# Sums of a softmax taken from 16 columns of ones beside the values, and turned by VectorE in 32x32 blocks

### What does this kernel compute?

```python
Q, K, V = layernorm(x) @ Wq.T + bq, ctx @ Wk.T + bk, ctx @ Wv.T + bv     # split into 16 heads of 16
energy = einsum('bhqd,bhkd->bhqk', Q, K) / sqrt(16)
attn = softmax(energy, axis=-1)
x = x + einsum('bhqk,bhkd->bhqd', attn, V) @ Wo.T + bo
x = x + expert_of_each_token(layernorm(x))          # 8 experts, 256 -> 1024 -> 256, best expert by a router
```

### What does the change do?

Each head gets its own stationary block of 32 columns: 16 values and 16 ones. One matmul then gives 16 rows of weighted values and 16 equal rows of sums, and nothing accumulates; the products of `sum_probs` are left out. The results no longer have features on partitions in the order that the output projection needs: the two heads of a strip lie in different columns, in runs of 32 queries, so that a block of 32x32 holds one head's values and sums for 32 queries. DVE turns all 16 column blocks of the bank (128x512), which puts queries on partitions and a head's values and sums beside each other; it takes the reciprocal of one sum per head (128x16), multiplies the values by it (128x256, spread over 16 columns), and turns the result back in 32x32 blocks, which gives `oT` as before. ACT copies the values in one operation instead of two. The memsets of zeros and of `ones_pair` become one memset of ones.

```diff
-        v_pair = sb("v_pair", [P, 2, KC, STRIPS, PAIR * PAIR, HD])
+        v_ones = sb("v_ones", [P, 2, HEADS, 2, HD])
-        recips = sb("recips", [P, D])
+        turned = sb("turned", [P, HEADS, 2, HD])
+        recips = sb("recips", [P, HEADS])
+        weighed = sb("weighed", [P, HEADS, HD])
...
-                g.memset(v_pair[:], 0.0)
-                g.memset(ones_pair[:], 0.0)
+                g.memset(v_ones[:], 1.0)
...
-                for i in range(PAIR):
-                    g.memset(ones_pair[:, i, HD * (PAIR - 1 - i):HD * (PAIR - i)], 1.0)
-
...
-                strips = v_pair[:, b % 2].rearrange("p c j m d -> p (c j) m d")
-                for i in range(PAIR):
-                    ins = a.copy(strips[:, :, PAIR - i], V_BANK[:, 0:D].rearrange("p (r e d) -> p r e d", e=PAIR, d=HD)[:, :, i])
+                ins = a.copy(v_ones[:, b % 2, :, 0], V_BANK[:, 0:D].rearrange("p (h d) -> p h d", d=HD))
...
                 dve.wait_ge(sm["av_ready"], b + 1)
-                v.reciprocal(recips[:], U_BANK[:, D:2 * D]).then_inc(sm["recip_done"], 1)
+                v.transpose(turned[:].rearrange("p h m d -> p (h m d)"), U_BANK[:]).then_inc(sm["turned_done"], 1)
+                dve.wait_ge(sm["turned_done"], b + 1)
+                v.reciprocal(recips[:], turned[:, :, 1, 0]).then_inc(sm["recip_done"], 1)
                 dve.wait_ge(sm["recip_done"], b + 1)
+                v.tensor_tensor(weighed[:], turned[:, :, 0], recips[:].unsqueeze(2).broadcast_to([P, HEADS, HD]), ALU.mult)\
+                    .then_inc(sm["weighed_done"], 1)
+                dve.wait_ge(sm["weighed_done"], b + 1)
                 wait_for(dve, "y_ready", b)
-                v.tensor_tensor(oT[:].rearrange("p c s -> p (c s)"), U_BANK[:, 0:D], recips[:], ALU.mult)\
+                v.transpose(oT[:].rearrange("p c s -> p (c s)"), weighed[:].rearrange("p h d -> p (h d)"))\
                     .then_inc(sm["o_done"], 1)
...
-            def sum_probs():
-                for i in range(PAIR):
-                    for j in range(STRIPS):
-                        ins = t.matmul(U_BANK[STRIP * j:STRIP * (j + 1), D:2 * D], ones_pair[:, i],
-                                       probsT[:, j, i::PAIR], start=(i == 0), stop=(i == PAIR - 1))
-                return ins
...
-                            two = v_pair[:, b % 2, c, j, PAIR * i:PAIR * (i + 1)].rearrange("p m d -> p (m d)")
-                            t.matmul(U_BANK[STRIP * j:STRIP * (j + 1), P * c:P * (c + 1)], two, probsT[:, j, PAIR * c + i],
-                                     start=(i == 0), stop=(i == PAIR - 1))
-                sum_probs().then_inc(sm["av_ready"], 1)
+                            both = U_BANK[STRIP * j:STRIP * (j + 1), 2 * P * c:2 * P * (c + 1)]
+                            ins = t.matmul(both.rearrange("p (t i s) -> p t i s", i=PAIR, s=STRIP)[:, :, PAIR - 1 - i],
+                                           v_ones[:, b % 2, PAIR * (STRIPS * c + j + 1) - 1 - i].rearrange("p m d -> p (m d)"),
+                                           probsT[:, j, PAIR * c + i], start=True, stop=True)
+                ins.then_inc(sm["av_ready"], 1)
```

More of the change, by code:

```diff
@@ L95, in cross_attention_moe_kernel @@
         bk_pair = sb("bk_pair", [P, PAIR, KC])
-        ones_pair = sb("ones_pair", [P, PAIR, STRIP])
         xn = sb("xn", [P, 2, D])
@@ L162, in cross_attention_moe_kernel @@
             bv_rep_done bv_ready bo_done ln1_stats ln1_aggr ln1_root xn_done xb_done xT_ready xT_taken q_ready q_taken qa_done
-            k_ready k_taken v_ready v_taken s_ready max_done nm_ready q2_done st_ready exp_done av_ready recip_done o_done
+            k_ready k_taken v_ready v_taken s_ready max_done nm_ready q2_done st_ready exp_done av_ready turned_done recip_done weighed_done o_done
             y_ready x1_done ln2_stats ln2_aggr ln2_root xn2_done x2T_ready x2T_taken logits_ready logits_taken
```

### What does the profiler show before the change?

One profiled execution on the slowest core, in us unless ns is written; L12 is line 12 of the kernel. 1 busy time (PEld: TensorE's weight loads), 2 busy tenths in 40 slices (PEclk: granted clock), 3 DMA queues, 4 the chain that ended last, 5 costly groups with the idle time before them and its releaser, 6 DMA issues. The chain is left out here.

```text
span 342.4 us, 9262 instructions
## 1 busy us (share of the span) xinstructions
PE 324.2 (95%) x3317; PEld 280.9 (82%) x3317; DVE 156.1 (46%) x350; ACT 139.0 (41%) x433; POOL 155.5 (45%) x400
## 2 busy tenths in 40 slices
PE   7899999999999999988999899999999999999990
PEld 6677877787778777766888899999999999999990
DVE  2657778777777778998272111111121111111200
ACT  2555555555555555435431333223332223332220
POOL 5786666666666674667236622223322221111121
PEclk9999999999999999999999999999999999999997
DMA  5991444454400000173239766655456674445100
GB/s 168 322 348 47 155 155 155 156 155 155 156 34 33 33 33 33 32 260 116 70 119 351 234 243 176 250 200 186 172 186 192 198 213 174 150 146 197 59 2 0
DMA packets 28700, 51.90 MB, mean 152 GB/s; under 512 B 3117, under 2 KB 18607, under 8 KB 28528
## 3 DMA queue, kind: packets, MB, share of 16 engines
q1 hardware_dynamic: 24720, 43.00, 36.6%
q0 software_dynamic: 2944, 8.13, 8.7%
q10 hardware_dynamic: 992, 0.17, 0.3%
HBM read 45.01 MB, written 7.21 MB: 152 GB/s over the span
## 5 line engine op out<-in xcount | busy, mean ns | idle before, releaser
L520 ACT ACTIVATE hT<-bank,b_sb 128x128 f32<-128x128 f32 x184 | 52.4, 368 | 108.7 <-PE bank L1096 107.7
L1096 PE MATMUL bank<-xeT,w_slot 128*128 128x128 f32 x736 | 86.9, 275 | 1.5 <-issue 1.2
L1096 PEld LDWEIGHTS bank<-xeT,w_slot 128*128 128x128 f32 x736 | 85.8, 192 | 3.0 <-issue 2.0
L1111 PE MATMUL bank<-w_sb,hT 128*128 x368 | 83.0, 379 | 0.4 <-ACT hT L520 0.4
L1111 PEld LDWEIGHTS bank<-w_sb,hT 128*128 128x128 f32 x368 | 68.3, 190 | 9.1 <-issue 0.6
L392 POOL DMA_INDIRECT out<-y_sb,scatter_i x23 | 23.1, 1006 | 107.7 <-DVE y_sb L825 101.6
L631 DVE TENSOR_REDUCE peaks<-bank 128x4 f32<-128x512 f32 x64 | 39.7, 684 | 0.7 <-PE bank L867 0.7
L810 DVE COPY xeT<-bank 128x256 f32<-128x256 f32 x20 | 8.5, 424 | 66.4 <-PE bank L1082 66.4
L485 ACT ACTIVATE probsT<-bank 128x512 f32<-128x512 f32 x64 | 33.0, 603 | 10.9 <-PE bank L955 10.9
L825 DVE TENSOR_TENSOR y_sb<-gathered,bank 128x256 f32<-128x256 f32 x23 | 9.7, 421 | 52.8 <-PE bank L1111 52.8
L464 ACT ACTIVATE k_pair<-bank,bk_pair,own 128x128 f32<-128x128 f32 x64 | 24.0, 456 | 14.8 <-PE bank L916 14.8
(11 more groups left out here) (154 smaller groups left out, 417.7 us busy)
## 6 DMA issues: line engine op xcount, KB each, us to landing
w_slot<-in_w SPq DMA_DIRECT2D x23, 1024.0 KB, 5.4
w_sb<-in_w SPq DMA_DIRECT2D x8, 1024.0 KB, 6.0
records<-record SPq DMA_DIRECT2D x16, 256.0 KB, 2.3
gathered<-in_x SPq DMA_DIRECT2D x3, 512.0 KB, 7.8
gathered<-in_ctxT SPq DMA_DIRECT2D x3, 512.0 KB, 7.5
b_sb<-in_b SPq DMA_DIRECT2D x1, 1024.0 KB, 10.4
gathered<-records,gather_i POOLq DMA_INDIRECT x23, 4.5
out<-y_sb,scatter_i POOLq DMA_INDIRECT x23, 2.4
```

The source lines that it names most:

```text
L520: ins = a.activation(hT[:, s % 2, c], H_BANK[s % 2][c // 4][:, P * (c % 4):P * (c % 4 + 1)], ACT.Gelu, bias=b1_sb[:, bass.ds(e * FC + c, 1)])
L1096: ins = t.matmul(H_BANK[s % 2][f // 4][:, P * (f % 4):P * (f % 4 + 1)], w1_slot[:, s % 2, c, P * f:P * (f + 1)], xeT[:, s % 2, c], start=( ...
L1111: ins = t.matmul(Y_BANK[s % 2][:, 0:D], hT[:, s % 2, c], w2_flat[:, bass.ds(e * (FC * D) + c * D, D)], start=(c == 0), stop=(c == FC - 1))
```

### How long did it take before?

| | us |
|---|---|
| median of 3 runs | 344.95 |
| lowest and highest run | 344.48, 345.17 |
| profiled execution | 344.3 |
| its span, from the first to the last instruction | 342.4 |
| PE busy in the span | 324.2 (95%) |
| DVE busy in the span | 156.1 (46%) |
| mean granted TensorE clock | 0.994 of full speed |

### What happened to the run time?

The kernel after takes 336.41 us (median of 4 runs, 336.09 to 337.42) against 345.06 for the kernel before beside it (344.48 to 345.39). The profiled execution took 336.09, its span is 334.3 where before has 342.4. Forecast were a time of 336.5 and a span of 334.0.

The account below looks back on a forecast made before the run. The attention loop was taken as bound by PE by only some half a microsecond, with the DVE chain behind. Terms for blocks 1 to 15 and the last projection summed to 8.4 us, giving 336.5 us, range 335.0 to 340.0.

Parts of the forecast that it names:

- block 2: Attention block without a routing product yet: the shift at 33.38 could start at 33.23, a gain of 0.15 us.
- blocks 3 to 12: The ten steady attention blocks, each 0.57 us shorter: 5.7 us together.
- block 13: Block that also counts early ranks ahead of the turning: its shift could start at 134.52 instead of 135.30, 0.78 us.
- blocks 14 and 15, to the shift: PE's saving in block 14 is lost to waiting for POOL, but block 13's shorter weighing counts: 0.2 us.
- from there to the last projection: Block 15's projection gains 0.2 us from the weighing, the last projection 0.53 us.
- PE gives 0.87, the block takes 0.57: Steady block: dropping the sums frees 0.87 us on PE, but the maxima are late next, so 0.57 us comes through.
- The weighing inside 2.42: DVE's four-step weighing, from the shift's end: 1.88 us (bounds 1.6 to 6.2), unnoticed by the loop up to 2.42 us.
- The meeting with POOL: POOL's output bias addition may lie on DVE's multiplication or a transpose: up to 0.5 us more, weighing 2.4, the edge.
- (a): Rival: slow DVE transposes; the gain is used up at a weighing of 2.88 us, 359 at 4 ns; chance 0.09.
- (b): Rival: weighing of 2.6 to 2.8 us by slower transposes or longer POOL meeting; 341, between 338 and 342; chance 0.13.
- (c): Rival: results in runs of 32 columns slow the values' matmuls, so no PE time is saved; 344 to 345; chance 0.03.
- (d): Rival: PE's whole 0.87 us comes through in each block, which would need earlier maxima; 331 to 333; chance 0.04.

Follow-up runs that it names:

- the second profile of the kernel after: The kernel after run again without any edit, beside the runs with POOL's bias addition moved: 337.29 us, ratio 0.9764; its profile has a span of 335.9.
- The two kernels with half the maxima: Maxima taken over the first 64 of 128 keys: in the kernel after 331.13 us, ratio 0.9610; in the kernel before 343.68 us, ratio 0.9977.
- 3.35: The kernel after with the first transpose (128x512 from PSUM) done three times, a weighing of 3.35 us: 353.62 us, ratio 1.0245.
- The kernel of 2.90: The kernel after with the last transpose (128x256) done twice, a weighing of 2.90 us: 343.48 us, ratio 0.9948.
- the two kernels with half the change each: Kernel before with the sums' products in block 0 alone, 337.07 us; kernel after with eight products with ones put back, 344.20 us.

### Why was the prediction right, and where it was not?

Where the 8.1 us of span came from, each term down to block 15 the difference in the shifts' starts from one block to the next, read from one profile of each kernel:

| step | forecast | measured |
|---|---|---|
| start and block 0 | 0 | −0.16 |
| block 1 | 0.87 | 0.86 |
| block 2 | 0.15 | 0.16 |
| blocks 3 to 12 | 5.7 | 5.82 |
| block 13 | 0.78 | 0.87 |
| blocks 14 and 15, to the shift | 0.2 | −0.08 |
| from there to the last projection | 0.73 | 0.80 |
| expert stage | 0 | −0.17 |
| sum | 8.4 | 8.1 |

With the second profile of the kernel after the sum is 6.5: the terms of blocks 1 and 3 to 15 are within 0.02 of these, but block 2 has −0.15, the way to the last projection 0.08, with the lower clock, and the expert stage −0.70. The prediction had no term for the clock. That the time came out within 0.1 of 336.5 is therefore luck, as the same kernel took 337.29 in the next set; that it lies in the range is not, as the steady blocks carry it in both.

**PE gives 0.87, the block takes 0.57.** Right, and the step that carried the sum. The gain per steady block is 0.58, the turning follows the maxima after 0.05, and PE waits 0.25 for them (some 0.3 forecast). The two kernels with half the maxima show the bound from both sides: PE before, the maxima after.

**The weighing inside 2.42.** Right in its verdict, and the slack measured 2.43. The terms: 128x512 transpose 0.705 (0.70), reciprocal 0.253 (0.20), multiplication 0.53 (0.43), 128x256 transpose 0.445 (0.43), gaps 0.11 (0.12), together 2.04 (1.88). From the shift's end it is 1.96, because the first transpose is recorded as starting 0.08 before that end, as the old reciprocal did by 0.09; the prediction's sum left this out, and so looks nearer than its terms were. The reciprocal was mis-sized by taking the row's pace per element as the nearer end: 16 elements at that pace would be 0.11, and even an operation on 8 elements (line 741) takes 0.17 in the same trace. The multiplication was 0.10 longer in the steady block by the meeting with POOL, which the prediction had named but left out of the sum; in the second profile it is 0.42 to 0.43, and the weighing 1.87. The extra that the Trainium skill warns of in chained operations ("VectorE: DVE Perf Modes", Rules for kernel authors) does not show between the operations here: the gaps between the four are 0.04, 0.04 and 0.03. The same page's 311 ns for 128x128 bf16 (The three transpose paths), scaled by columns, gave 1.24 and 0.62, where 0.705 and 0.445 were measured: from the two sizes here a transpose takes (705 − 445) / 256 = 1.02 ns for a column and some 185 ns besides, an estimate across a PSUM and an SBUF source.

**The meeting with POOL, "up to 0.5 more, the edge".** Named, and too cheap. With one more transpose in the chain the multiplication went to 1.00, 0.58 above its 0.42. Alone that would have stayed at the edge, 1.85 + 0.58 = 2.43; the kernel with one more 0.445 transpose shows it well beyond. The kernel after had 0.47 us of slack (2.43 − 1.96), and only 0.06 to 0.16 of the meeting fell on it in the steady blocks of its first profile, none in the second.

**Blocks 13 to 15.** Block 13 kept PE's whole 0.87, not 0.78, because DVE runs without a wait from block 12's weighing to these maxima: they end 8.12 after the shift before, in the kernel before 8.23. The gain of 0.2 from block 13's weighing did reach DVE (`tiles` ends 3.19 after the shift instead of 3.48) but not block 15: the step that failed is that POOL's slot codes would come as fast as before after DVE's early places. From `tiles` to the slot codes it took 9.86 us, before 9.49. In the rows of block 14 above `own_queries` has 1.17 where it meets the new multiplication (0.93 before), and `fold` 0.71 instead of 0.21 beside DVE's line 712. In the kernel before it was another POOL operation that met that line:

```profile
147.40 0.81 DVE L712 TENSOR_TENSOR gathered<-iota_row,place 128x640 f16<-128x640 f32 x1
...
147.62 0.65 POOL L380 TENSOR_TENSOR slot_code<-slot_sum,slot_f 128x3 f32<-128x3 f32 x1
```

That one takes 0.19 in the kernel after, so +0.24 + 0.50 − 0.46 = 0.28 of the 0.37; another 0.07 is POOL's line 302, 0.71 beside the first half of line 712 where it had 0.64. The second profile of the kernel after has the same 9.86, and the kernel with the sums in block 0 alone, which has the old weighing, 9.51. No run was made to separate the parts. Block 15's projection waits 0.32 for the weighing instead of 0.60, and the last one 0.26: both as foreseen in kind, 0.07 better in size.

**The rivals.** (a) asked for transposes of 2.13 us together; they take 1.15. Its price list, 12 blocks beyond the slack and three serial places, can be held against the kernels with longer weighings: for 2.60 it gives 341.0 beside a before of 345.14 (measured 340.82); for 3.35, 352.2 (353.62, 1.4 more, not followed up). The kernel of 2.90 fits only with the 2.33 that the weighing takes in block 13, where no meeting falls on it, as the price of the serial places: 343.8 (343.48), where 2.90 throughout would give 345.5. (b), 341, asked for a weighing of 2.6 to 2.8; the kernel with the 128x512 transpose once more has 2.60 and 340.82. (c) fell: the values' group is 1.08 with results in runs of 32. (d) needs earlier maxima, as the kernel with half of them shows.

The start's −0.16 and the expert stage's −0.17 are no larger than what differs between profiles: in the two kernels with half the change each the first shift starts at 14.52 (old weighing) and 14.51 (new), in the others with the new weighing and whole maxima between 14.63 and 14.94, and the expert stage takes 179.56 and 180.09 in the two profiles of the kernel after. No run looked into them.

### What carries over to other kernels?

An engine that is 98% busy can be the bound by only half a microsecond: find the one place in the loop where a step does not follow its releaser at once, and measure from there how much of a saving comes through before the next chain is late (here 0.58 of 0.87). Work that is moved to another engine is free in the loop as long as its chain ends inside the slack at its consumer (here 2.43 us), and costs one for one beyond; outside the loop, where that engine is what is waited for, it costs at once. Count in that slack the operations of other engines that a shifted schedule may lay on it: here moving one POOL operation was worth 4 to 5 us in one kernel and nothing in its neighbour.

### What did the runs show of the hardware?

A DVE operation with both operands in SBUF and a POOL operation on SBUF hold each other up: the second does most of its work after the first has ended. The multiplication's length in the kernel after shows it. In an early steady block it starts 0.43 after POOL's addition:

```profile
42.57 0.73 POOL L334 TENSOR_TENSOR gathered<-gathered,bo_all 128x256 f32<-128x256 f32 x1
...
43.00 0.58 DVE L644 TENSOR_TENSOR weighed<-turned,recips 128x256 f32<-128x256 f32 x1
```

It ends at 43.58, 0.28 after POOL's 43.30. At 86.27 it starts 0.48 after POOL's start, takes 0.53 and ends at 86.80, again 0.28 after POOL's 86.52; in the kernel with the 128x256 transpose twice it starts 0.01 after, takes 0.99, and ends at 81.08, 0.28 after 80.80. So the price of a meeting can be worked out: the end is POOL's end plus 0.28 at each of these starts, up to some 0.6 more than the 0.42 alone. Where DVE comes first it is POOL that waits: `fold`, 0.21 alone, ends at 139.97, 0.07 after DVE's line 712 (139.90). The transposes, with one operand, were not held up: 0.72 beside POOL's addition at 78.79, 0.70 to 0.71 otherwise. The Trainium skill states this as a lock that the loser waits out ("SBUF — State Buffer", Who interferes with whom); the rows agree, but for 0.14: the second ends 0.28 or 0.07 after the first where alone it takes 0.42 or 0.21.
